# Summing gathered rows by one float32 product, and layer norm statistics combined over two groups

## What was changed

The three bf16 products of each list become one float32 product of the gathered rows with a float32 `sel`, and the subtractions that made the parts are gone; TensorE now waits for the gather itself. The counting product reads the high halves of the float32 `sel` as bf16. `bn_aggr` is replaced by elementwise operations on the two halves that bn_stats reports: the difference and the sum of their means and the sum of their squared deviations, for two groups at once, and the square root, reciprocal and shift are also taken for two groups at once. ScalarE's normalisation runs one group later.

```diff
--- before.py
+++ after.py
@@ -16,7 +16,7 @@
 
 def gnn_resnorm_kernel(nc, x, src, dst, W, b, agg_weight, hi_scratch, place_scratch, out, most=128):
     f32, i32 = mybir.dt.float32, mybir.dt.int32
-    bf16, f16, f32r = mybir.dt.bfloat16, mybir.dt.float16, mybir.dt.float32r
+    bf16, f16 = mybir.dt.bfloat16, mybir.dt.float16
     ALU, ACT, AX = mybir.AluOpType, mybir.ActivationFunctionType, mybir.AxisListType.X
     P = 128
     N, D = x.shape
@@ -87,7 +87,7 @@
         ident_bf = sb("ident_bf", [P, P], bf16)
         not_earlier = sb("not_earlier", [P, 4, P], bf16)
         iota_nb = sb("iota_nb", [P, NB], f16)
-        iota_win = sb("iota_win", [P, 2 * GN], f16)
+        iota_win = sb("iota_win", [P, 2 * GN])
         iota_hi = sb("iota_hi", [P, HI, 2], bf16)
         part = sb("part", [P, 1])
         part_half = sb("part_half", [P, 1])
@@ -183,22 +183,21 @@
         xt = sb("xt", [P, R, 4, D])
         h = sb("h", [P, R, 4, D])
         y = sb("y", [P, R, 4, D])
-        sel = sb("sel", [P, 2, LISTS, SW], bf16)
-        rest = sb("rest", [P, 2, LISTS, D])
-        xl = sb("xl", [P, 2, LISTS, D], bf16)
-
-        def halves(tile, ring):
-            return tile[:].rearrange("p r k d -> p (r k d)").bitcast(bf16).rearrange(
-                "p (r k d two) -> p r k d two", r=ring, k=LISTS, two=2)
-
-        top, middle = halves(xg, RX), halves(rest, 2)
+        sel = sb("sel", [P, 2, LISTS, SW])
+
+        selh = sel[:].rearrange("p r k n -> p (r k n)").bitcast(bf16).rearrange(
+            "p (r k n two) -> p r k n two", r=2, k=LISTS, two=2)[:, :, :, :, 1]
         aggT = sb("aggT", [P, RO, GN])
         deg = sb("deg", [P, 2, GN], bf16)
         stats = sb("stats", [P, R, 4, 6])
-        mv = sb("mv", [P, R, 4, 2])
-        std = sb("std", [P, R, 4])
-        rstd = sb("rstd", [P, R, 4])
-        shift = sb("shift", [P, R, 4])
+        apart = sb("apart", [P, 2, 8])
+        within = sb("within", [P, 2, 8])
+        both = sb("both", [P, 4, 8])
+        between = sb("between", [P, 2, 8])
+        var = sb("var", [P, 2, 8])
+        std = sb("std", [P, 4, 8])
+        rstd = sb("rstd", [P, 4, 8])
+        shift = sb("shift", [P, 4, 8])
 
         baw = sb("baw", [P, D])
         xg1 = sb("xg1", [P, D])
@@ -276,8 +275,6 @@
         s_x = [sem(f"s_x{i}") for i in range(R)]
         s_st = [sem(f"s_st{i}") for i in range(R)]
         s_sel = sem("s_sel")
-        s_upper = sem("s_upper")
-        s_lower = sem("s_lower")
         s_agg = sem("s_agg")
         s_sum = sem("s_sum")
         s_aggc = sem("s_aggc")
@@ -286,7 +283,9 @@
         s_out = sem("s_out")
         s_h = sem("s_h")
         s_stats = sem("s_stats")
-        s_mv = sem("s_mv")
+        s_parted = sem("s_parted")
+        s_between = sem("s_between")
+        s_var = sem("s_var")
         s_std = sem("s_std")
         s_rstd = sem("s_rstd")
         s_y = sem("s_y")
@@ -676,22 +675,22 @@
                 def aggregate(g, u, n, period, m, mn):
                     last_group = g == GA - 1
                     q = u % 2
-                    pe.wait_ge(s_lower, min(g + 2, GA) if u % SPAN_G == SPAN_G - 1 else g + 1)
+                    if u % SPAN_G == 0:
+                        pe.wait_ge(s_first[m], 16 * mn + 16)
+                    pe.wait_ge(s_rest[m][u % SPAN_G], (16 * mn + 16) * len([k for k in CLASS[u % SPAN_G] if k]))
                     if u % SPAN_G < SPAN_G - 1:
                         pe.wait_ge(s_sel, LISTS * period + sum(len(c) for c in CLASS[:u % SPAN_G + 1]))
                     elif last_group:
                         pe.wait_ge(s_sel, LISTS * period + LISTS)
                     else:
+                        m1 = (m + 1) % RX
+                        pe.wait_ge(s_first[m1], 16 * mn + (32 if m1 == 0 else 16))
                         pe.wait_ge(s_sel, LISTS * period + LISTS + 1)
                     lists = lists_of(g)
                     at_least(pe, s_aggc, g - 1)
                     for i, (ring, half, k, cols, nodes) in enumerate(lists):
-                        nc.tensor.matmul(AGG[q][:, nodes], top[:, ring, k, :, 1], sel[:, half, k, cols],
-                                         start=(i == 0), stop=False, skip_group_check=True)
-                        nc.tensor.matmul(AGG[q][:, nodes], middle[:, half, k, :, 1], sel[:, half, k, cols],
-                                         start=False, stop=False, skip_group_check=True)
-                        last = nc.tensor.matmul(AGG[q][:, nodes], xl[:, half, k], sel[:, half, k, cols],
-                                                start=False, stop=(i == len(lists) - 1), skip_group_check=True)
+                        last = nc.tensor.matmul(AGG[q][:, nodes], xg[:, ring, k], sel[:, half, k, cols],
+                                                start=(i == 0), stop=(i == len(lists) - 1), skip_group_check=True)
                     last.then_inc(s_sum, 1)
                     if q == 1:
                         at_least(pe, s_degc, g // 2 - 1)
@@ -700,7 +699,7 @@
                             for row, group in ((0, even), (32, odd)):
                                 if i < len(group):
                                     ring, half, k, cols, nodes = group[i]
-                                    last = nc.tensor.matmul(DEG[g // 2 % 2][row:row + 32, nodes], ones_deg[:], sel[:, half, k, cols],
+                                    last = nc.tensor.matmul(DEG[g // 2 % 2][row:row + 32, nodes], ones_deg[:], selh[:, half, k, cols],
                                                             start=(i == 0), stop=(i == len(group) - 1), skip_group_check=True)
                         last.then_inc(s_agg, 2)
 
@@ -969,17 +968,9 @@
                 def select(g, u, n, period, m, mn):
                     dve.wait_ge(s_idx, period + 1)
                     at_least(dve, s_agg, g - (SPAN_G + 2))
-                    mine = CLASS[u % SPAN_G]
-                    lists = slice(mine[0], mine[-1] + 1)
-                    if u % SPAN_G == 0:
-                        dve.wait_ge(s_first[m], 16 * mn + 16)
-                    dve.wait_ge(s_rest[m][u % SPAN_G], (16 * mn + 16) * len([k for k in mine if k]))
-                    V.tensor_tensor(rest[:, m % 2, lists], xg[:, m, lists], top[:, m, lists, :, 1], ALU.subtract).then_inc(s_upper, 1)
-                    for k in mine:
+                    for k in CLASS[u % SPAN_G]:
                         V.tensor_scalar(sel[:, m % 2, k, 0:WIDTH[k]], iota_win[:, WIN[k]:WIN[k] + WIDTH[k]],
                                         now[:, m, k, 1:2], None, ALU.is_equal).then_inc(s_sel, 1)
-                    dve.wait_ge(s_upper, g + 1)
-                    V.tensor_tensor(xl[:, m % 2, lists], rest[:, m % 2, lists], middle[:, m % 2, lists, :, 1], ALU.subtract).then_inc(s_lower, 1)
 
                 def add_x(g, u, n, period, m, mn):
                     dve.wait_ge(s_out, g + 1)
@@ -993,23 +984,47 @@
                     for j in range(4):
                         V.bn_stats(stats[:, u, j], h[:, u, j]).then_inc(s_stats, 1)
 
-                def combine(g, u, n, period, m, mn):
-                    dve.wait_ge(s_stats, 4 * g + 4)
-                    dve.nop(nofuse=True)
-                    for j in range(4):
-                        V.bn_aggr(mv[:, u, j], stats[:, u, j]).then_inc(s_mv, 1)
+                def split(g, u, n, period, m, mn):
+                    if u % 2:
+                        dve.wait_ge(s_stats, 4 * g + 4)
+                        at_least(dve, s_y, 4 * g - 28)
+                        six = stats[:, u - 1:u + 1].rearrange("p r j s -> p (r j) s")
+                        V.tensor_tensor(apart[:, g // 2 % 2], six[:, :, 1], six[:, :, 4], ALU.subtract).then_inc(s_parted, 1)
+                        V.tensor_tensor(within[:, g // 2 % 2], six[:, :, 2], six[:, :, 5], ALU.add).then_inc(s_parted, 1)
+                        V.tensor_tensor(both[:, g // 2 % 4], six[:, :, 1], six[:, :, 4], ALU.add).then_inc(s_parted, 1)
+
+                def square(g, u, n, period, m, mn):
+                    if u % 2:
+                        p = g // 2
+                        dve.wait_ge(s_parted, 3 * p + 1)
+                        V.scalar_tensor_tensor(between[:, p % 2], apart[:, p % 2], 0.25, apart[:, p % 2], ALU.mult, ALU.mult
+                                               ).then_inc(s_between, 1)
+
+                def variance(g, u, n, period, m, mn):
+                    if u % 2:
+                        p = g // 2
+                        dve.wait_ge(s_between, p + 1)
+                        dve.wait_ge(s_parted, 3 * p + 2)
+                        at_least(dve, s_std, p - 1)
+                        V.scalar_tensor_tensor(var[:, p % 2], within[:, p % 2], 1.0 / D, between[:, p % 2], ALU.mult, ALU.add
+                                               ).then_inc(s_var, 1)
 
                 def invert(g, u, n, period, m, mn):
-                    dve.wait_ge(s_std, g + 1)
-                    V.reciprocal(rstd[:, u], std[:, u]).then_inc(s_rstd, 1)
```

(37 more changed lines are left out.)

## The computation

```python
# x (100000, 128) f32; src, dst (50000,) i32; W (128, 128); b (128,); agg_weight (1,)
messages = jnp.einsum('ei,oi->eo', x[dst], W) + b
out = jax.ops.segment_sum(messages * agg_weight, src, num_segments=x.shape[0])
h = x + out
m, v = jnp.mean(h, -1, keepdims=True), jnp.var(h, -1, keepdims=True)
return (h - m) / jnp.sqrt(v + 1e-5)
```

## Where the time went without the edit

| | before |
|---|---|
| time, median of 3 | 1285.29 us (1282.22 to 1293.58) |
| the profiled execution's own time | 1288.08 us |
| its span in the trace | 1286.4 us |
| TensorE products, weight loads: busy | 887.4 us (69%), 632.7 us (49%) |
| VectorE busy | 860.0 us (67%) |
| ScalarE busy | 655.4 us (51%) |
| GpSimd busy | 605.2 us (47%) |
| mean granted clock of TensorE | 0.808 |
| chain that ended last | PE 55%, issue 23%, DVE 9% |

### Its profile

How to read it: one execution, slowest core, us unless ns; L and a number is a source line. 1 busy time by engine, 2 the same in 40 slices (tenths; PEclk the granted TensorE clock), 3 DMA queues, 4 the chain that set the end, 5 groups by cost and what they waited for, 6 DMA issues and landing times.

```text
span 1286.4 us, 24246 instructions
## 1 busy us (share of the span) xinstructions
PE 887.4 (69%) x7748; PEld 632.7 (49%) x7773; DVE 860.0 (67%) x3868; ACT 655.4 (51%) x1683; POOL 605.2 (47%) x608
## 2 busy tenths in 40 slices
PE   5766767667654477777777667767777677766785
PEld 5433333333323355555555555545665556555564
DVE  7864545545563477667776677667776777766787
ACT  0334444344340365555655556555655556555568
POOL 2344443444437544455444554455544555445520
PEclk9788887778786687777877888778776878788788
DMA  1000000000021344445544554445444544444543
GB/s 52 18 27 18 26 18 18 26 18 18 18 88 51 98 147 147 147 152 166 147 150 143 152 166 147 133 153 160 146 150 143 164 155 148 143 149 152 158 145 137
DMA packets 81229, 141.20 MB, mean 110 GB/s; under 512 B 19553, under 2 KB 20589, under 8 KB 81101
## 3 DMA queue, kind: packets, MB, share of 16 engines
q1 hardware_dynamic: 62476, 110.55, 26.7%
q0 software_dynamic: 18624, 29.08, 9.0%
HBM read 87.64 MB, written 51.93 MB: 108 GB/s over the span
## 4 chain that ended last, share of the span: by engine, by line
PE 55%; issue 23%; DVE 9%; another core or an unknown queue 6%; ACT 5%; POOL 1%; DMA 0%; ACTq 0%; SPq 0%; DVEq 0%; POOLq 0%
PE bank L719 19%; PE bank L646 8%; PE bank L693 5%; PE bank L691 5%; PE bank L689 5%; PE bank L703 5%; PE bank L716 3%; ACT oh_s L1053 2%; ACT same_hi L1033 1%; PE bank L585 1%; DVE stats L994 1%; DVE oh_hi L770 1%; ACT y L1087 1%; DVE sel L979 1%
## 5 line engine op out<-in xcount | busy, mean ns | idle before, releaser
L517 POOL DMA_INDIRECT xg<-in_x,now x441 | 450.3, 1021 | 423.5 <-DVE now L965 289.1
L1087 ACT ACTIVATE y<-h,shift,rstd 128x128 f32<-128x128 f32 x784 | 320.3, 480 | 0.0
L988 DVE SCALAR_TENSOR_TENSOR h<-bank,aw,xt 128x512 f32<-128x512 f32 x196 | 146.5, 747 | 247.2 <-remote 164.3
L719 PE MATMUL bank<-wT,aggT 128*128 128x128 f32 x1568 | 292.5, 342 | 18.5 <-issue 17.9
L719 PEld LDWEIGHTS bank<-wT,aggT 128*128 128x128 f32 x1568 | 248.0, 240 | 53.1 <-issue 38.3
L1074 ACT COPY aggT<-bank 128x512 f32<-128x512 f32 x196 | 112.0, 571 | 246.7 <-remote 155.6
L480 POOL DMA_INDIRECT place_scratch<-word_col,place_row x141 | 141.5, 1004 | 175.1 <-DVE place_row L864 123.5
L689 PE MATMUL bank<-sel,xg 128*128 128x308 bf16 (+11 forms) x685 | 190.8, 288 | 19.2 <-DVE xl L982 15.6
L691 PE MATMUL bank<-sel,rest 128*128 128x308 bf16 (+11 forms) x685 | 193.5, 284 | 6.3 <-issue 6.3
L693 PE MATMUL bank<-sel,xl 128*128 128x308 bf16 (+11 forms) x685 | 181.3, 282 | 13.0 <-issue 12.8
L994 DVE BATCH_NORM_STATS2 stats<-h 128x6 f32<-128x128 f32 x784 | 169.4, 278 | 0.2
(11 more groups left out here) (154 smaller groups left out, 1088.6 us busy)
## 6 DMA issues: line engine op xcount, KB each, us to landing
xt<-in_x SPq DMA_DIRECT2D x195, 256.0 KB
out<-y SPq DMA_DIRECT2D x195, 256.0 KB, 2.1
xg<-in_x,now POOLq DMA_INDIRECT x441
hi_row<-hi_scratch SPq DMA_DIRECT2D x50, 128.0 KB
place_scratch<-word_col,place_row POOLq DMA_INDIRECT x141
place_scratch<-scattered SPq DMA_DIRECT2D x1, 441.0 KB, 3.5
scattered<-place_scratch SPq DMA_DIRECT2D x1, 441.0 KB, 3.3
src_rows<-in_src SPq DMA_DIRECT2D x1, 192.0 KB
```

What stands on the lines that cost most here:

```text
L517: nc.gpsimd.indirect_dma_start(out=xg[:, m, k], out_offset=None, in_=x, in_offset=bass.IndirectOffsetOnAxis(ap=now[:, m, k, 0:1], axis=0)) ...
L719: last = nc.tensor.matmul(OUT[u % RO][:, nodes[j]], aggT[:, u % RO, nodes[j]], wT[:], start=False, stop=True, skip_group_check=True)
L988: V.scalar_tensor_tensor(h[:, u].rearrange("p j d -> p (j d)"), OUT[u % RO][:], aw[:], xt[:, u].rearrange("p j d -> p (j d)"), ALU.mult, A ...
L1087: nc.scalar.activation(y[:, u, j], h[:, u, j], ACT.Identity, bias=shift[:, u, j:j + 1], scale=rstd[:, u, j:j + 1]).then_inc(s_y, 1)
```

## A guess before measuring

The prediction took TensorE as the bound: 95 of its estimated 120 us of added work were paid on top of the kernel before, VectorE's saving lying off the chain, giving 1380 us, between 1205 and 1440.

## Timing with the edit

The edit cost 7.3% of the run time.

The changed kernel takes 1376.42 us (median of 10 runs, 1370.00 to 1383.03), the kernel before 1283.31 us beside it (10 runs): a ratio of 1.0727, with a 95% interval of 1.0686 to 1.0767. The loss is 93 us, and it lies in the second stage, whose first sum starts at 388 us before and at 383 us after.

A forecast was written before the change was run, and what follows sets the result against it.

The forecast's parts named there:

- TensorE's added work as what is paid: In the periods of four groups, TensorE sets the chain of waits, so most of its added work, 95 us, is paid.
- That pause: In every four groups, TensorE waits about 3 us (3.11) for nothing the trace names; this could swallow part of its added work.
- The size of the float32 product: In TensorE's sums, one float32 product costs about 3.9 instead of 2.5 ns a column: estimated 2.5 us more in four groups.
- the 95 us of the sum: The part of TensorE's estimated 120 us of added work that the prediction took as lengthening the kernel.
- a term of 120: TensorE's added work for the float32 products: 2.5 us of 18.0 in four groups, 120 us over 49 fours.
- VectorE's relief: On VectorE, subtractions and most aggregation go, short operations come, selection gets dearer: net 2 to 3 us less in four groups.
- The case on the other side: VectorE and ScalarE set TensorE's wait; lighter VectorE, faster TensorE pace: 2 us less per four, about 1190 us; faster: chance 0.28.

## Looking back

### Why the prediction was right in its time and wrong in its cause

The prediction was 1380 us, and the kernel takes 1376. Time and direction came out as forecast; the reason that was given for them did not hold, and the closeness is luck.

**The main cause.** GpSimd's gathers hold back TensorE's signals, the semaphore changes that tell ScalarE and VectorE that a product is done. In the changed kernel, near the gathers, 221 of 374 of TensorE's signals came over 1 us after the records of the work had ended, up to 8 us in a period that was read row by row; away from them 3 of 91. Each period of four groups therefore has a stretch of about 14 us, from VectorE's copy that starts the period's nine gathers to the release of the held signals, and a rest. Before the change enough signals got through early that TensorE's projection for the period's last addition of x ran inside the stretch: that addition came at 14.25 us, and the period ended 3.6 us behind it, at 17.8. After the change ScalarE gets the sums and counts that this projection waits for only with the release. TensorE stands still for 5.9 us, projects behind the release, the last addition comes at 17.7 us, and the period takes 20.0. Over 49 periods the 2.2 us make 107 us by the medians; 93 were measured. Two experiments carry this. With the gathers left out from the fifth period on, the late signals are gone, and the change is then 40 us faster (1020.9 against 1060.7 us). And with the copy made about 2.9 us earlier in the kernel before, no work added, that kernel takes 6.5% more, and a second addition of x falls behind the release (3.6 us after the first in one such period).

The Trainium skill, "Perfetto Trace Analysis", section "Per-instruction lifecycle", bears on how such a trace is read: the end of a TensorE record is estimated from the instruction's size, and the semaphore is changed only when PSUM has acknowledged the writes. Without gathers the two agree here within 0.01 us in the median; with them a record's end says little of when the next engine may go on. No run here shows why the acknowledgement or the signal is held.

**The step that failed: TensorE's added work as what is paid.** The prediction took TensorE for the bound and let most of its added work lengthen the kernel. That was read from a chain of waits that was TensorE and little else, with 3.1 us in four groups in which TensorE seemed to wait for nothing. That pause was TensorE waiting for ScalarE's copy of the edge counts, which waited for TensorE's own held signal: the copy shows 1.65 us of "remote" ahead of it, the profile's word for a wait whose end it can join to no record of this core, and ends at 913.05, and TensorE goes on at 913.15. What sets the time instead is which signals get out before the release. Taking the statistics for two groups at once, with TensorE's work left as it was, cost 9.2% by itself (1410.6 us); and without gathers the kernel before is bound by VectorE, busy for 197.7 of 200 us, and not by TensorE (162.6).

**The size of the float32 product.** Estimated were 2.5 us more in four groups, 120 us over all, from 3.9 ns a column at the slower pace. That was too much. Three lists of 672 columns, at the slower pace (granted clock 0.5, 1.2 GHz), before and after:

```profile
915.56 0.35 PE L689 MATMUL bank<-sel,xg 128*128 128x171 bf16 x1
...
917.09 0.37 PE L693 MATMUL bank<-sel,xl 128*128 128x193 bf16 x1
```

```profile
949.72 2.45 PE L692 MATMUL bank<-sel,xg 128*128 128x171 f32 x6
```

From the start of the first product to the end of the last that is 1.90 us for the three 16-bit products of each list and 2.45 us for the float32 one, which shows as two records a list. At the faster pace (granted clock 1.0, 2.4 GHz) the medians are 1.03 and 1.30 us for the same lists, 1.09 and 1.46 us for the four lists of 695 columns, and 1.11 and 1.57 us for those of 729. A group of 672 columns thus costs 0.55 us more at the slower pace, and the groups 0.27 to 0.46 us more at the faster one. Over all 196 groups, without the overlap with the product ahead, the sums took 235 us before (at a mean granted clock of 0.80) and 302 us after (at 0.85): 67 us more, or 1.4 us in four groups. A column of the float32 product took 3.3 ns at the slower pace (2.24 us for 672 without that overlap), not the 3.9 of products of 128 columns.

So the 95 us of the sum, most of a term of 120 that measures 67, and the 93 us of the measurement agree by accident. Where the gathers are left out, TensorE carries the product and the kernel is faster. For the product alone, with the statistics as before (1399.2 us, 8.5%), and so for the whole change, these runs can't part the added work from the lost order.

The Trainium skill, "FP8 and Floating Point Precision", section "TensorE Precision Notes", has a true float32 product as four passes through the array. Against three 16-bit products that is an estimate of 1.33 times; the rows here show 1.29 times at the slower pace (2.45 to 1.90 us) and 1.27 to 1.41 times at the faster, loads included.

**VectorE's relief.** Two to 3 us less in four groups were expected, and 2.45 came (120 us over 49 periods). It was counted as nothing, since the chain did not follow VectorE. Without the gathers it is worth more than the product costs.

**The case on the other side,** a lighter VectorE that shortens the pause and a TensorE that holds its faster pace, with about 1190 us, has its direction from what happens without the gathers: there the granted clock goes from 0.93 to 1.00 between 700 and 900 us, and the gain is 40 us. With them TensorE pauses in every period, and the mean clock shows no gain (0.808 before, 0.796 after). The stated range began at 1205 us, above this case's own time.

**What stays open.** Which delay decides how many signals get through in a period. Less time on VectorE is not it: with two subtractions that nothing reads in each group the changed kernel took 1380.6 us, 9.8% above before, and the statistics for two groups alone, with four aggregations that nothing reads, 1389.2 us against 1258.8. Nor is it the normalisation a round later, which alone changes nothing (0.9993). Nor does a copy made later in the changed kernel win the loss back (7.1% above before). What was left untried is the shift and the reciprocal that come only in every second round.

The traces hold a clue that no run tests. In the kernel before, in 43 of the 44 periods that begin and end with a copy which starts gathers, the fourth of the nine gathers lasts about 1.47 us by its record and not 0.95 (one of them starts at 908.99 us), and the third addition comes by 12.7 us at the latest; the one period without it has its third addition at 14.0 us and takes 20.1 us. In the kernel with the normalisation a round later, 40 of 44 periods have it and take at most 18.6 us, and the other four take 19.9 to 21.5. In the seven slower kernels no fourth gather lasts over 1.4 us (0 of 308). So a longer gather goes together with an early third addition, within one kernel too. Whether it lets the signals through, and what makes it longer, is not shown; the changed kernel with the later copy also has periods of 16.9 us without one.

### What to carry to other kernels

Where a core's own signals show up as "remote" on one core, compare the semaphore's time with the end of the record before taking TensorE for the bottleneck, and look at what the indirect DMAs do at that time. A pipeline with fixed lags can settle into a longer period when an engine's step moves, also when work is taken away; so cost a change both by its work and by which step of the period it moves across the wait that all share. And when two products are priced from a trace, measure both from start to end in the same way and at the same clock. A quick test of such a change is to leave that wait's cause out in both kernels, here the gathers: the order of the two turned round.

### What the runs showed of the hardware

TensorE's signals were late by up to 8 us while GpSimd's indirect DMAs were under way, though ScalarE's and VectorE's were not (0 of 392 and 1 of 527 in the changed kernel), and four of them came out within 0.3 us at the end. With the gathers left out from the fifth period on, the kernel before takes 224 us less (1285.1 to 1060.7) and the changed one about 358 less (1.0727 times 1285.1, less 1020.9), though no engine waits for the gathered data in the periods read row by row. In the first stage, whose scatters are indirect DMAs too, TensorE's signals come late in the kernel before as well (about half, 151 of 313, by over 1 us near a scatter, against 6 of 111 away from one); that was not taken apart.
